# Small-head attentions: where GpSimd stages tokens, and which engine masks the keys

**Trace summary.** How to read it: one execution, slowest core, us unless ns; L and a number is a source line. 1 busy time by engine, 2 the same in 40 slices (tenths; PEclk the granted TensorE clock), 3 DMA queues, 4 the chain that set the end, 5 groups by cost and what they waited for, 6 DMA issues and landing times. The chain is left out here.

```text
span 3184.9 us, 53926 instructions
## 1 busy us (share of the span) xinstructions
PE 2563.8 (80%) x17466; PEld 1881.0 (59%) x17466; DVE 1515.8 (48%) x3187; ACT 1058.8 (33%) x2077; POOL 659.1 (21%) x721
## 2 busy tenths in 40 slices
PE   5887899477835579999856899979999999878984
PEld 3665565255513356666623778868888888555552
DVE  5664522445556556666455456542334433452224
ACT  3443033144435355555335222213223223103331
POOL 1110055255500032222150000010000000005651
PEclk8886899578756799999878999989999999979997
DMA  5000122200020000000010200000000000312224
GB/s 178 0 0 26 33 80 88 73 1 0 0 80 0 28 4 3 5 5 5 4 68 0 88 7 5 7 26 22 0 0 0 0 0 0 108 35 70 83 80 158
DMA packets 39388, 109.11 MB, mean 34 GB/s; under 512 B 8119, under 2 KB 22327, under 8 KB 36279
## 3 DMA queue, kind: packets, MB, share of 16 engines
q1 hardware_dynamic: 26991, 74.15, 6.9%
q0 software_dynamic: 12288, 33.57, 3.5%
HBM read 84.63 MB, written 23.07 MB: 34 GB/s over the span
## 5 line engine op out<-in xcount | busy, mean ns | idle before, releaser
L1087 PE MATMUL banks<-h_features,arena 128*128 (+1 forms) x3072 | 353.3, 277 | 3.1 <-PEq L122 3.1
L1087 PEld LDWEIGHTS banks<-h_features,arena 128*128 128x128 f32 x3072 | 347.3, 193 | 6.0 <-issue 3.8
L1077 PE MATMUL banks<-arena 128*128 128x512 f32 x640 | 287.3, 598 | 7.0 <-PEq L122 7.0
L1151 PE MATMUL banks<-arena,work_L_xattn 128*128 128x256 f32 x1024 | 241.4, 390 | 3.8 <-PEq L1149 3.8
L1151 PEld LDWEIGHTS banks<-arena,work_L_xattn 128*128 128x128 f32 x1024 | 195.0, 195 | 35.4 <-issue 9.4
L1077 PEld LDWEIGHTS banks<-arena 128*128 128x128 f32 x640 | 116.3, 190 | 154.7 <-issue 153.5
L957 ACT ACTIVATE work_L_self<-banks 128x512 f32<-128x512 f32 x192 | 114.7, 597 | 274.1 <-ACTq L158 274.1
L920 POOL TENSOR_TENSOR inverse_deviation<-variance,minus_half 128x1 f32<-128x1 f32 x48 | 26.0, 541 | 842.4 <-POOLq L919 842.4
L1602 PE MATMUL banks<-arena 128*128 x512 | 188.4, 491 | 6.7 <-PEq L1669 0.3
L1510 POOL DMA_INDIRECT arena<-rows_L_ffn,work_L_ffn x128 | 125.2, 978 | 227.8 <-POOLq L1519 150.6
L957 ACT ACTIVATE arena<-banks 128x512 f32<-128x512 f32 x192 | 102.4, 597 | 196.9 <-ACTq L158 196.9
(11 more groups left out here) (315 smaller groups left out, 4918.1 us busy)
## 6 DMA issues: line engine op xcount, KB each, us to landing
work_L_ffn<-parts_L_ffn SPq DMA_DIRECT2D x16, 512.0 KB, 4.8
arena<-in_L_ffn_at_gu SPq DMA_DIRECT2D x1, 5632.0 KB
arena<-in_L_ffn_at_gu SPq DMA_DIRECT2D x4, 1408.0 KB
rows_L_ffn<-h_tokens SPq DMA_DIRECT2D x2, 2048.0 KB, 8.4
work_L_ffn<-parts_L_ffn SPq DMA_DIRECT2D x16, 256.0 KB, 2.8
arena<-in_L_ffn_at_w SPq DMA_DIRECT2D x4, 1024.0 KB
arena<-in_L_xattn_at_wq SPq DMA_DIRECT2D x2, 2048.0 KB
arena<-in_L_xattn_at_wo SPq DMA_DIRECT2D x2, 2048.0 KB
```

Of the source, the lines that this page charges most:

```text
L1077: ins = pe.matmul(out, lhs[k], rhs[k][:, c * BANK:(c + 1) * BANK], start=(k == 0), stop=(k == len(lhs) - 1))
L1087: ins = pe.matmul(out[:, t * P:t * P + P], weights(4 * c + t, k), G["hT"][:, k, bass.ds(i * P, P)], start=(k == 0), stop=(k == KT - 1))
L1151: ins = pe.matmul(y_bank[:, 0:DIM], s["oT"][:, t, :], w["wo"][:, t, :], start=(t == 0), stop=(t == FT - 1))
```

**Timings so far.**

- time, median of 3 runs: 3183.64 us (3181.82 to 3185.01)
- profiled execution, its own time: 3186.73 us
- its span: 3184.9 us
- mean granted clock of TensorE: 0.888
- busy: PE, DVE, ACT, POOL: 2563.8, 1515.8, 1058.8, 659.1 us
- granted clock in the slices of 80 us from 637 to 876 us (layer 1's attention): 0.7, 0.8, 0.7

**Reference program.**

```python
def _L1_xattn_ref(x, y, Wq, bq, Wk, bk, Wv, bv, Wkv_dca, bkv_dca, qn_w, qn_b, kn_w, kn_b, kn_dca_w, kn_dca_b, Wo, bo):
    ...
    def _ln(t, w, b):
        m = jnp.mean(t, axis=-1, keepdims=True)
        v = jnp.var(t, axis=-1, keepdims=True)
        return (t - m) * jax.lax.rsqrt(v + EPS) * w + b
    ...
    k_dca = _ln(kv_dca[:, :, 0], kn_dca_w, kn_dca_b)
    ...
    q = _ln((x @ Wq + bq).reshape(b, s1, H, HD), qn_w, qn_b)
    ...
    k = _ln(kv[..., :HD], kn_w, kn_b)
    ...
    ctx = _attn(qT, k.transpose(0, 2, 1, 3), v.transpose(0, 2, 1, 3))
    ...
    ctx_dca = _attn(qT, k_dca.transpose(0, 2, 1, 3), v_dca.transpose(0, 2, 1, 3))
    ...
    ctx = ctx + DCA_WEIGHT * ctx_dca
    return ctx @ Wo + bo
...
x = x + jnp.tanh(g_xattn[1]) * _L1_xattn_ref(_layernorm(x, axis=-1), ctx_1024, ...)
```

**Patch.** GpSimd stages tokens one tile earlier (tile i+3 in step i, behind the context of tile i+1), adds the bias before it takes the root, and takes the root last in a step. In layer 1 ScalarE scales and shifts the keys once, unmasked, with two instructions into a new buffer `kT`; VectorE, at the end of its step, multiplies `kT` by each of the four head masks into `km`; and the scores wait for that too. In layer 0 only GpSimd's order changes. `ln_k` loses its masks, and `headmask` is a new constant.

```diff
--- before.py
+++ after.py
@@ -253,7 +253,8 @@
         w["tokmask"] = ar.get(2, P)
         w["keymask"] = ar.get(2)
         w["ln_q"] = ar.get(2)
-        w["ln_k"] = ar.get(M, 2, 2)
+        w["ln_k"] = ar.get(2, 2)
+        w["headmask"] = ar.get(M)
         w["bv"] = ar.get(2, KT, P)
     else:
         w["wq"] = ar.get(KT, DIM)
@@ -276,6 +277,7 @@
         s["mean"] = ar.get(4 * DIM // D)
         s["o2"] = ar.get(H, 2, D)
         s["raw"] = ar.get(2 * DIM)
+        s["kT"] = ar.get(KT, P)
     s["yb"] = ar.get(DIM)
     return w, s
 
@@ -329,35 +331,50 @@
         own = Link(pool, sem("pool_own"))
         pool.memset(s["vm"], 0.0).then_inc(sem("values_cleared"), 1)
 
-        def body(i, ahead2, ahead, now, behind, behind2):
-            if ahead2:
-                tok = bass.ds((i + 2) * P, P)
-                pool.wait_ge(sem("tokens_used"), 1).then_inc(sem("tokens_used"), -1)
-                if rope:
-                    pool.tensor_copy(s["cts"], G["cT"][:, tok])
-                else:
-                    own(pool.tensor_copy(s["cts"], G["cT"][:, tok]))
-                    for c in range(2):
-                        pool.tensor_tensor(s["cts2"][:, c, :], s["cts"], w["tokmask"][:, c, :], ALU.mult)
-                pool.tensor_copy(s["hts"], G["hT"][:, :, tok]).then_inc(sem("tokens_staged"), 1)
+        def tokens(i):
+            tok = bass.ds(i * P, P)
+            pool.wait_ge(sem("tokens_used"), 1).then_inc(sem("tokens_used"), -1)
+            if rope:
+                pool.tensor_copy(s["cts"], G["cT"][:, tok])
+            else:
+                own(pool.tensor_copy(s["cts"], G["cT"][:, tok]))
+                for c in range(2):
+                    pool.tensor_tensor(s["cts2"][:, c, :], s["cts"], w["tokmask"][:, c, :], ALU.mult)
+            pool.tensor_copy(s["hts"], G["hT"][:, :, tok]).then_inc(sem("tokens_staged"), 1)
+
+        def context(i):
+            pool.wait_ge(sem("context_used"), 1).then_inc(sem("context_used"), -1)
+            ins = pool.tensor_copy(s["ctv"], G["cT"][:, bass.ds(i * P, P)])
+            if not rope:
+                own(ins)
+                for c in range(2):
+                    ins = pool.tensor_tensor(s["ctv2"][:, c, :], s["ctv"], w["tokmask"][:, c, :], ALU.mult)
+            ins.then_inc(sem("context_staged"), 1)
+
+        def root():
+            pool.wait_ge(sem("ln_go"), 1).then_inc(sem("ln_go"), -1)
+            pool.tensor_tensor(s["st"][:, 1, :], s["st"][:, 0, :], G["minus_half"][:, 0:2 * H], ALU.pow)\
+                .then_inc(sem("ln_done"), 1)
+
+        def body(i, ahead3, ahead2, ahead, now):
             if ahead:
-                pool.wait_ge(sem("context_used"), 1).then_inc(sem("context_used"), -1)
-                ins = pool.tensor_copy(s["ctv"], G["cT"][:, bass.ds((i + 1) * P, P)])
-                if not rope:
-                    own(ins)
-                    for c in range(2):
-                        ins = pool.tensor_tensor(s["ctv2"][:, c, :], s["ctv"], w["tokmask"][:, c, :], ALU.mult)
-                ins.then_inc(sem("context_staged"), 1)
-            if ahead2 and not rope:
-                pool.wait_ge(sem("ln_go"), 1).then_inc(sem("ln_go"), -1)
-                pool.tensor_tensor(s["st"][:, 1, :], s["st"][:, 0, :], G["minus_half"][:, 0:2 * H], ALU.pow)\
-                    .then_inc(sem("ln_done"), 1)
+                context(i + 1)
+            if ahead3:
+                tokens(i + 3)
             if now:
                 x = G["x"][:, i, :]
                 pool.tensor_tensor(x, x, s["yb"], ALU.add).then_inc(sem("x_biased"), 1)
-
+            if ahead2 and not rope:
+                root()
+
+        tokens(0)
         pool.wait_ge(sem("bias_ready"), 1).then_inc(sem("bias_ready"), -1)
-        each_step(pool, body)
+        for i in range(-2, 0):
+            body(i, True, True, i == -1, False)
+        with pool.Fori(0, TILES - 3) as i:
+            body(i, True, True, True, True)
+        for i in range(TILES - 3, TILES):
+            body(i, False, i + 2 < TILES, i + 1 < TILES, True)
         norm_all_pool(pool, G)
 
     @block.scalar
@@ -381,11 +398,12 @@
                     act.activation(s["km"][:, :, j, :], k, ACT.Identity, scale=w["headmask"][:, j:j + 1])
                 ins = act.activation(s["qT"], q, ACT.Copy)
             else:
-                for j in range(M):
-                    for c, (lo, hi) in enumerate(seg):
-                        keys = k.rearrange("p t (b n) -> p t b n", b=2)[:, :, :, lo:hi]
-                        out = s["km"][:, :, j, :].rearrange("p t (b n) -> p t b n", b=2)[:, :, :, lo:hi]
-                        act.activation(out, keys, ACT.Identity, scale=w["ln_k"][:, j, c, 0:1], bias=w["ln_k"][:, j, c, 1:2])
+                for c, (lo, hi) in enumerate(seg):
+                    keys = k.rearrange("p t (b n) -> p t b n", b=2)[:, :, :, lo:hi]
+                    out = s["kT"].rearrange("p t (b n) -> p t b n", b=2)[:, :, :, lo:hi]
+                    ins = act.activation(out, keys, ACT.Identity, scale=w["ln_k"][:, c, 0:1], bias=w["ln_k"][:, c, 1:2])
+                own(ins)
+                act.sem_inc(sem("keys_turned"), 1)
                 ins = act.activation(s["qT"], q, ACT.Identity, scale=w["ln_q"][:, 0:1], bias=w["ln_q"][:, 1:2])
             own(ins)
             act.sem_inc(t_free[ring.at], 1)
@@ -458,6 +476,8 @@
         def scores(b):
             if b == 0:
                 pe.wait_ge(sem("heads_turned"), 1).then_inc(sem("heads_turned"), -1)
+                if not rope:
+                    pe.wait_ge(sem("keys_masked"), 1).then_inc(sem("keys_masked"), -1)
             out = s_banks[b % 2]
             pe.wait_ge(s_free[b % 2], 1).then_inc(s_free[b % 2], -1)
             rows = slice(M * D * b, M * D * b + M * D)
@@ -681,6 +701,13 @@
             e.sem_inc(sem("heads_used"), 1)
             e.sem_inc(sem("heads_ready"), 1)
 
+        def mask_keys():
+
+            e.wait_ge(sem("keys_turned"), 1).then_inc(sem("keys_turned"), -1)
+            for j in range(M):
+                ins = e.tensor_scalar(s["km"][:, :, j, :], s["kT"], w["headmask"][:, j:j + 1], None, ALU.mult)
+            ins.then_inc(sem("keys_masked"), 1)
+
         def below_max(b0):
 
             src, dst = [], []
@@ -776,6 +803,8 @@
                 values()
             if ahead2:
                 variances()
+            if ahead:
+                mask_keys()
 
         each_step(dve, body_rope if rope else body_ln)
         norm_all_vector(e, link, G, L["eps"], turned=L["tail"] == "hT")
@@ -2460,8 +2489,8 @@
     o[n + "ln_q"] = np.stack([a["L1_xattn_qn_w"][p % 16], a["L1_xattn_qn_b"][p % 16]], 1)
     ln_k = np.stack([np.stack([a["L1_xattn_kn_w"], a["L1_xattn_kn_b"]]),
                      np.stack([a["L1_xattn_kn_dca_w"], a["L1_xattn_kn_dca_b"]])])[:, :, p % 16].transpose(2, 0, 1)
-    mine = (p[:, None] % 64) // 16 == np.arange(4)[None]
-    o[n + "ln_k"] = np.where(mine[:, :, None, None], ln_k[:, None], np.float32(0))
+    o[n + "ln_k"] = ln_k
+    o[n + "headmask"] = ((p[:, None] % 64) // 16 == np.arange(4)[None]).astype(np.float32)
     n = "L1_ffn."
     o[n + "w1"], o[n + "w2"] = rows(a["L1_ffn_w1"].T), rows(a["L1_ffn_w2"].T)
     o[n + "b1"], o[n + "b2"] = repeat(a["L1_ffn_b1"]), repeat(a["L1_ffn_b2"])
```

**Predicted.** Layer 1's loop through GpSimd's root was taken to set a 16.0 us step; opened, VectorE's and TensorE's chain closes it at 14.2 us (13.8, or 15 at lower clock). 1.8 us less in 16 steps, about 28 us: 3156 us, range 3136 to 3172.

**After the run.** The kernel now needs 1.1% less time.

The changed kernel took 3148.9 us, the median of four runs (3143.57 to 3153.14), against 3182.73 us before (3172.63 to 3185.01): a ratio of 0.9893, 95% interval 0.9871 to 0.9914, 33.8 us less. The profiled execution itself took 3153.14 us.

A forecast was written before the change was run, and what follows sets the result against it.

The forecast's parts named there:

- The loop: Layer 1's attention: root, bias, token staging, projection, squares, variances and next root set the step, 16.0 us over all tiles.
- the chain that follows it: Layer 1 after the change: VectorE's maxima to values, 8.4 us, then TensorE to the scores and next maxima, about 13.8 us.
- the size of the gain per step: Layer 1's attention: a new step of 14.2 us, 1.8 us less in 16 steps, about 28 us.
- the stretch from the end of the values to the scores: Layer 1, TensorE's values' projection, output and turning: 4.9 us before, partly a wait for ScalarE, 0.5 to 1 us gained.
- The gain that was counted for ScalarE: Layer 1: eight key instructions (2.90 us) become two, taking about 2.2 us off ScalarE, 0.5 to 1 us counted as gained.
- the prediction's figure for the lower clock: Layer 1's step after the change where TensorE runs at the lower clock: 15 us, against about 13.8 us otherwise.
- The masks on VectorE: Layer 1: four masks, an estimated 0.4 us each, fall into VectorE's wait between variances and scores and should cost little.
- The way to the other side: Layer 1: masks last before scores, TensorE at lower clock, step 16.3 us, near 3189 us; slower by over 0.2%: 0.03.
- Layer 0: Layer 0's attention has no root and its staging has slack there, so a gain of zero was counted.

**Why the prediction was right in the total and uneven in its terms.**

**The main cause.** Most of the gain comes from GpSimd's order in layer 1's attention. Before, a tile's root (5.44 us) stood in GpSimd's list ahead of the staging of the next tile's tokens, so that the next projection, its squares, its variances and the next root all waited for it. That loop closed ten of the 13 steady steps, in which VectorE waited 0.9 to 2.9 us for the squares before the variances; the mean step was 15.98 us. With GpSimd's new order alone (its first tokens staged early with it), and the masks left on ScalarE, the kernel took 3156.4 us against 3183.0, and the step was 15.09 us. With the masks moved to VectorE and GpSimd's old order it took 3190.7 us, 0.18% more than before. A root made 2.9 us longer in the changed kernel left the steady step at 15.10 us, against 15.05, so the root no longer closes it.

**The loop was named rightly**, though the one step that the prediction read it from, of 14.9 us, is one of the three in which the loop did not come last: its variances began 0.44 us behind VectorE's own values, with the squares ready, as in every steady step after the change. Named rightly too was the chain that follows it: row maxima, values, then TensorE's values, output and turning, and the scores. In the changed kernel's trace that chain is 8.4 + 5.2 + 1.2 = 14.8 us in one step, and 15.05 us on average.

**The step that failed is the size of the gain per step.** The prediction took 1.8 us off each of 16 steps, about 28 us, with a new step of 14.2 us between 13.8 at TensorE's higher clock and 15 at the lower. The 13 steady steps gave 0.93 us each, 12.1 us. The term at fault is the stretch from the end of the values to the scores, 4.9 us before, of which 0.5 to 1 us was to go when ScalarE's key work shrank. It was 5.2 us in the step read after: the output took 2.08 us, as in a step before the change, and 1.13 us where the clock was full. The gain that was counted for ScalarE did not come: with GpSimd's new order and the eight masked key instructions left on ScalarE the steady step was 15.09 us, against 15.05 with two. In the step that the prediction read, ScalarE was done 1.2 us ahead of the scores. In ten of the 13 steady steps before, TensorE did wait 0.3 to 1.3 us for ScalarE between two halves of the turning; with GpSimd's new order and the output at the lower clock that wait is gone, with eight instructions or with two. Whether it comes back with eight at the full clock was not run. What the stretch hangs on is TensorE's clock: with unused work ahead of its two waits the granted clock rose from 0.79 to 1.00 (2.4 GHz throughout) between 700 and 800 us, the stretch fell to 3.3 us, the step to 12.87 us and the kernel to 3113.5 us. So the step stayed at the prediction's figure for the lower clock, 15 us, and taking a value between the two cases was too hopeful. The Trainium skill, page "TensorE: Matmul & The Clock Gate", Part 1, says of this gate that "the default state is throttled, and activity releases the throttle"; the trace agrees, in that TensorE's work that served nothing raised the granted clock to 1.00.

**What made up for it was not in the prediction.** First, 7.0 us came ahead of the first root: the change stages the first tile's tokens before GpSimd waits for the bias. With these two lines swapped back and all else as changed, the first root came 37.3 us after the layer's mark, as before the change, in place of 30.3, and the kernel took 3158.7 us. Second, the two steps in which the pipeline fills gave 10.8 us, in which VectorE had waited 8.7 and 3.5 us for the squares of the old loop: 32.2 us from the first root to the third, and 21.4 after. With the end's 0.6 us the pieces, 7.0, 10.8, 12.1 and 0.6, make up the 30.4 us of layer 1, near the 28 us forecast. The right total rests on two errors of opposite sign, and its closeness is luck in that.

**The masks on VectorE** were forecast to cost little. They took 1.55 us for four where 1.6 was counted, and ended 2.2 us ahead of the scores. The way to the other side, a step of 16.3 us closed by them, did not come about. What they bring on top of GpSimd's order is 4.2 us of layer 1 by the traces (293.9 to 289.7 us), 3.1 us of them ahead of the third root; the times of the two kernels (ratios 0.9913 and 0.9893 with overlapping intervals) don't settle it. Why the masks alone made the kernel slower is read from one trace only: the mean step was 16.92 us in place of 15.98, and the granted clock from 640 to 830 us 0.70 in place of 0.78. In nine of its 13 steady steps the projection, which stood in the old loop, started 3.2 to 3.7 us after TensorE's work before it and ran at the lower clock; each of these took 17.4 us, as did the one steady step before the change with such a projection, and the four others took 15.7 to 16.3 us. That the clock is the whole of it wasn't tried.

**Layer 0** was counted as zero. Its traced time rose from 284.7 to 288.1 us, but with GpSimd's old order put back there it was 288.9, and the kernel took 3147.0 us against 3148.9. Over all traces it lay between 281.6 and 288.9 us with the old order (three traces) and between 286.4 and 292.9 with the new (five). The order alone is not the reason for the 3.4 us; a small cost of it is not ruled out, and what picks among the step lengths of layer 0 stays open.

**What to carry to other kernels.**

In an engine's list a long instruction holds up whatever stands behind it: look which short, ready work for the next round stands there, and whose chain it feeds. When a loop is opened, size the new step by the chain that then closes it at the clock that TensorE will have after its waits, not at a mean of both. And read the fill of the pipeline and the start of the layer apart from the steady steps: here they held more than half of the layer's gain (17.8 of 30.4 us).

**What the runs showed of the hardware that was not expected.**

Twelve unused 128-column turnings in a step, 1.7 us of TensorE's time, made the step 2.2 us shorter: they filled waits, and the work behind the waits ran in about half the time (the output 1.13 us in place of 2.08).

Once TensorE was at full clock, VectorE's list, with the masks in it, ran with hardly a gap and ended together with the chain through TensorE, at a step of 12.87 us: by this trace it is the next limit of this layer. That was not tried by taking work off VectorE.

The four masks took 1.55 us when GpSimd's bias addition of 128x256 ran into their start, as in nearly every steady step of the changed kernel, 1.14 us in the changed kernel's last steady step, where the addition had ended 1.1 us before, and 1.15 us in the kernel with the masks alone, where it came 4 to 5 us later. That the two engines get in each other's way was not tested apart from this.
